# Expert weights: one VectorE instruction per row of 64 for three heads, the fourth head's product moved off ScalarE

**Profile.** How to read it: one execution, slowest core, us unless ns; L and a number is a source line. 1 busy time by engine, 2 the same in 40 slices (tenths; PEclk the granted TensorE clock), 3 DMA queues, 4 the chain that set the end, 5 groups by cost and what they waited for, 6 DMA issues and landing times. The chain is left out here.

```text
span 2227.7 us, 35893 instructions
## 1 busy us (share of the span) xinstructions
PE 2104.9 (94%) x14950; PEld 1526.9 (69%) x14950; DVE 1259.3 (57%) x2098; ACT 916.9 (41%) x2207; POOL 72.6 (3%) x111
## 2 busy tenths in 40 slices
PE   6999898799999999989999999999999999989999
PEld 5773454478867877734446788778878778775587
DVE  4356289363336788899999210544344454456663
ACT  3234334153424333599996432332232232333442
POOL 0000000000000000100000000000000000000122
PEclk9999898799999999999999999999999999999999
DMA  6020000112110111020003144321121121232001
GB/s 241 20 103 1 1 1 3 40 57 76 38 44 20 57 38 57 20 95 19 1 1 114 58 132 151 100 68 62 44 87 44 44 87 44 68 115 93 1 1 38
DMA packets 84872, 127.01 MB, mean 57 GB/s; under 512 B 6998, under 2 KB 48470, under 8 KB 84248
## 3 DMA queue, kind: packets, MB, share of 16 engines
q1 hardware_dynamic: 84712, 124.73, 16.9%
HBM read 109.77 MB, written 14.94 MB: 56 GB/s over the span
## 5 line engine op out<-in xcount | busy, mean ns | idle before, releaser
L1228 ACT ACTIVATE R<-bank 128x512 f32<-128x512 f32 (+3 forms) x157 | 93.0, 597 | 459.2 <-PE bank L909 332.2
L1473 ACT ACTIVATE R<-R 128x64 f32<-128x64 f32 x1024 | 248.5, 370 | 0.0
L909 PE MATMUL bank<-cth,wmh 128*128 128x512 f32 x512 | 207.9, 406 | 8.5 <-ACT arena L1574 7.3
L909 PE MATMUL bank<-cth,wml 128*128 128x512 f32 x512 | 202.2, 395 | 0.0
L909 PE MATMUL bank<-ctl,wmh 128*128 128x512 f32 x512 | 201.9, 394 | 0.0
L508 PE MATMUL bank<-XN,arena 128*128 128x512 f32 x320 | 150.5, 623 | 0.0
L909 PEld LDWEIGHTS bank<-cth,wmh 128*128 128x128 f32 x512 | 96.1, 188 | 37.7 <-issue 16.7
L508 PE MATMUL bank<-Y,arena 128*128 128x512 f32 x256 | 117.1, 603 | 0.0
L2233 DVE COPY Y<-bank 128x512 f32<-128x512 f32 x128 | 79.5, 682 | 60.8 <-PE bank L947 60.8
L508 PEld LDWEIGHTS bank<-XN,arena 128*128 128x128 f32 x320 | 62.3, 201 | 74.0 <-issue 73.4
L909 PEld LDWEIGHTS bank<-cth,wml 128*128 128x128 f32 x512 | 96.2, 188 | 22.2
(11 more groups left out here) (417 smaller groups left out, 4414.5 us busy)
## 6 DMA issues: line engine op xcount, KB each, us to landing
H<-in_ctxT SPq DMA_DIRECT2D x30, 512.0 KB, 5.1
arena<-in_L_attn_mlp_w SPq DMA_DIRECT2D x8, 1024.0 KB, 5.2
arena<-spill SPq DMA_DIRECT2D x32, 256.0 KB, 5.5
spill<-R SPq DMA_DIRECT2D x3, 2048.0 KB, 8.3
spill<-XN SPq DMA_DIRECT2D x3, 2048.0 KB, 8.3
arena<-in_L_ffn_Wg SPq DMA_DIRECT2D x4, 1024.0 KB, 7.5
arena<-in_L_ffn_Wu SPq DMA_DIRECT2D x4, 1024.0 KB, 5.2
arena<-in_L_ffn_Wd SPq DMA_DIRECT2D x4, 1024.0 KB, 5.4
```

The costliest lines, as they stand in the source:

```text
L909: last = mm(b[:, :].rearrange("p (a c) -> p a c", a=2), w_, c_[:, k, :, :], start=(k == 0 and n_ == 0), stop=(k == 3 and n_ == 2))
L1228: fn(dst, src, ACT.Copy).then_inc(act_bank_free, 1)
L1473: last = fn(EE[n % 3][:, a:a + 64], RC["Ey"][:, t, h, :], ACT.Copy, scale=RC["Ex"][:, t, h, 8 * j + x:8 * j + x + 1])
```

**Starting point.**

| what | value |
|---|---|
| time, median of three runs | 2225.07 us (2224.7 to 2225.98) |
| profiled execution: its own time, and span | 2229.75 us, 2227.7 us |
| busy in the span: TensorE, VectorE, ScalarE | 94%, 57%, 41% |
| 950 to 1000 us, busy: TensorE, VectorE, ScalarE | 41.50, 49.28, 45.45 us of 50 |
| 1050 to 1100 us, busy: TensorE, VectorE, ScalarE | 46.45, 46.93, 50.00 us of 50 |
| the product of VectorE (L2125), first and last start of 32 | 950.6 and 1196.2 us |

**Computes.**

```python
sc, ix = top_k(sim, 8)                       # per half: x keys, y keys
all_sc = sx[..., :, None] + sy[..., None, :]
scores, pk = top_k(all_sc.reshape(b, t, H, 64), 8)
w = einsum('btd,bthkd->bthk', hidden_states, down_embed[idx])
w = silu(w) * softmax(scores)
experts_states = einsum('bthk,bthkd->btd', w, up_embed[idx])
```

**Change tried.** ScalarE makes the products of three heads only (24 instructions instead of 32). For these three heads VectorE does comparison and product in one instruction per row of 64, with the threshold as a scalar per partition read from memory (24 instructions). For the fourth head VectorE makes comparison and factor Ex in one instruction per row, with two such scalars (8 instructions), and then multiplies by Ey over 128 x 512. The comparison and the product over 128 x 2,048 are gone. The fourth head's work stands ahead of the wait for ScalarE.

```diff
--- before.py
+++ after.py
@@ -1467,7 +1467,7 @@
                     act.wait_ge(S["c_fac"], n + 1)
                 if n >= 3:
                     act.wait_ge(S["c_mul"], n - 2)
-                for h in range(PH):
+                for h in range(PH - 1):
                     for x in range(8):
                         a = 512 * h + 64 * x
                         last = fn(EE[n % 3][:, a:a + 64], RC["Ey"][:, t, h, :], ACT.Copy,
@@ -2119,10 +2119,19 @@
                 xs = slice(8 * j, 8 * j + 8)
                 if n:
                     dve.wait_ge(S["c_p"], n)
-                step(v.tensor_tensor(tmp, RC["Tx"][:, t, :, xs].unsqueeze(3).to_broadcast([128, PH, 8, 64]),
-                                     RC["Ry"][:, t].unsqueeze(2).to_broadcast([128, PH, 8, 64]), ALU.is_gt))
+                own = PH - 1
+                for x in range(8):
+                    last = v.tensor_scalar(tmp[:, own, x, :], RC["Ry"][:, t, own, :], RC["Tx"][:, t, own, 8 * j + x:8 * j + x + 1],
+                                           RC["Ex"][:, t, own, 8 * j + x:8 * j + x + 1], ALU.is_lt, ALU.mult)
+                step(last)
+                step(v.tensor_tensor(tmp[:, own], tmp[:, own], RC["Ey"][:, t, own, :].unsqueeze(1).to_broadcast([128, 8, 64]), ALU.mult))
                 dve.wait_ge(S["c_ee"], n + 1)
-                v.tensor_tensor(flat, flat, EE[n % 3], ALU.mult).then_inc(S["c_mul"], 1)
+                for h in range(own):
+                    for x in range(8):
+                        a = 512 * h + 64 * x
+                        last = v.scalar_tensor_tensor(tmp[:, h, x, :], RC["Ry"][:, t, h, :], RC["Tx"][:, t, h, 8 * j + x:8 * j + x + 1],
+                                                      EE[n % 3][:, a:a + 64], ALU.is_lt, ALU.mult)
+                last.then_inc(S["c_mul"], 1)
                 dve.wait_ge(S["c_mul"], n + 1)
                 step(v.tensor_tensor(flat[:, 0:1024], flat[:, 0:1024], flat[:, 1024:2048], ALU.add))
                 pj = RC["pj"][:, t % 2, :]
```

**Effect.** The edit cost 3.7% of the run time.

The kernel became slower: 2308.1 us (2306.87 to 2311.13) against 2225.53 us before, both medians of four runs, a ratio of 1.0372 (95% interval 1.0354 to 1.039), that is +82.6 us. The profiled execution has a span of 2306.9 us, 79.2 us more than before.

What follows compares the result with a forecast made beforehand. ScalarE and VectorE were taken to bound the 32 steps almost evenly, VectorE alone after the change. About 8 steps at +2.6 us and 24 at +2.2 us gave +73 us, so 2295 us, range 2258 to 2312.

Steps and rivals of the forecast that it cites:

- ScalarE bounds the late steps by 0.44 us, VectorE the early ones: In the 32 steps: late ones take 8.12 us with ScalarE never idle; relieving it gives back at most 0.44 us.
- A 128x64 instruction comes every 0.137 us, a scalar read adds 0.063 us: On VectorE, short-instruction spacing plus one scalar read: about 0.20 us for each of 24 fused instructions, 4.8 us a step.
- The eight instructions with two scalars take 0.22 us each: Fourth head on VectorE: 0.26 us each by the same sum, taken as 0.22 us for faster streaming, 1.7 us together.
- VectorE gets 7.2 us for 4.57: VectorE's work per step: two large instructions go, 33 come, including 0.7 us for the 128x512 multiplication; +2.6 us.
- All of it on the path: VectorE then bounds every step: about 8 steps at +2.6 us and 24 at +2.2 us, together +73 us.
- The other side: On VectorE, scalar reads are hidden: 0.13 us a row, 4.9 us a step, about 2225 us; chance of same time 0.05.

**Why the prediction was right, and where its sizes were off.**

The main cause of the slowdown, 2308.1 us for 2225.53: the change adds 2.81 us to VectorE's work in each of 32 steps that VectorE then bounds, and 2.41 us of these are scalars read per partition. With constants in place of these scalars, and the same instructions in number, shape and order, the kernel took 2229.88 us. The fusion of three heads alone, with the fourth left as it was, took 2266.5 us; the fourth head's move from ScalarE to VectorE alone took 2266.87 us.

- *ScalarE bounds the late steps by 0.44 us, VectorE the early ones.* This held, though the wait was a little smaller than the sum had it: 22 waits, 0.44 us in most and some 0.24 us in the last ones, 8.3 us in all, where 24 times 0.44 us, 10.6 us, were taken off. With a quarter of ScalarE's products left out and VectorE untouched, a late step fell from 8.12 to 7.71 us and the kernel took 2216.78 us for 2225.14. The gain that stood open was some 8 us.
- *A 128x64 instruction comes every 0.137 us, a scalar read adds 0.063 us.* Both sizes held: with constants the fused instruction came every 0.136 us, with the scalar every 0.196 us. So a scalar's cost does not hide behind the instruction in front. There was some luck in both. The 0.137 us was the busy time for each of the MAX8 instructions, which read one tensor and stand in runs of eight. One such run took 1.10 us, so they came every (1.10 - 0.21) / 7 = 0.127 us, and the rest was the end of the run. The 0.063 us was the difference between two instructions of 128x512 that add from PSUM banks, of which the dearer one makes an addition more besides reading a scalar. The Trainium skill, "Vector Engine (DVE) Microarchitecture Reference", section 5.2, gives 1.0417 ns for a column and some 75 ns for an instruction; 64 columns would take 142 ns by this estimate, and the trace with constants roughly agrees, at 136 ns.
- *The eight instructions with two scalars take 0.22 us each.* They came every 0.223 us; with constants every 0.102 us, less than the fused ones' 0.136. The 0.034 us between these two is what half the streaming of 64 columns would save: an instruction over 2,048 columns took 2,292 ns and one over 1,024 took 1,225 ns, 1.04 ns a column, and 32 columns are 0.033 us. The Trainium skill, "VectorE: DVE Perf Modes", section "The perf-mode tier table", has `tensor_scalar`, an operation of one tensor with scalars, run in a 2x mode for float32 in SBUF, and `tensor_tensor`, one of two tensors, in 1x; the 0.034 us agree with that, though the fused instruction is another one that reads two tensors. The two scalars, 0.121 us, are more than the whole of the rest.
- *VectorE gets 7.2 us for 4.57.* This is the term that was mis-sized: it measured 7.45 for 4.64 us, +2.81 where +2.6 was forecast. Most of it is the eight instructions with two scalars, 1.90 us for 1.7: eight times 0.22 is 1.76, and the last of a run is paid at its full length, and a little more, where the next one waits for its result. The 24 fused ones, 4.83 us for 4.8, came out close only because 0.20 us for each was 0.004 us too much, which made up for most of the same end.
- *All of it on the path.* This held: the spacing of the early steps went from 7.11 to 9.92 us (+2.81), of most late ones from 8.12 to 10.52 us (+2.40, with the wait for ScalarE gone). In six of the last seven it went to 10.72 us, as a short sum of 128x1 in these steps had stood in the shadow of that wait. The 31 distances between the first and the last sum of heads went from 245.6 to 325.2 us, +79.6, where +73 was forecast. The forecast had taken off a little more, for scalars that might be cheaper from memory than from the banks; but the 0.063 us had been measured with a scalar in SBUF and only a tensor in the bank, and the reads here cost 0.060 us. The time, 2308.1 us, came out 13 us above the 2295 forecast, near the upper end of the range.
- *The other side, that scalars are read while the instruction in front still streams, and the time stays at about 2225 us.* This was ruled out by the spacing of 0.196 us for 0.136. The run with constants is what the kernel would then have cost: 2229.88 us, still 0.17% over the kernel before.

TensorE's granted clock was 0.81 to 1.00 in the 50 us windows of the stretch (0.93 to 1.00 before), on the mean between its levels of 1.2 and 2.4 GHz; TensorE was busy 33 to 41 us of 50 there and waited for VectorE in between. This cost nothing that can be seen: VectorE waited for no engine, and with the three heads fused alone the clock was 1.00 from 1000 to 1200 us while VectorE was busy 49 us of 50 all the same.

**What to carry to other kernels.**

Fusing two passes over a wide tile into one pass per row trades streamed columns for instructions: here two passes of 2,048 columns (4.64 us) became 32 short instructions and one of 512 columns (7.45 us). Price the new instructions by the spacing of short ones in the trace, count the last of a run at its full length where the next one waits for its result, and add each scalar read per partition as a term of its own, 0.06 us here, which for 64 columns is nearly half as much again. Before work is moved from one engine to another, read how long the second engine waits for the first: that wait, up to 0.44 us a step here, is all that the move can give.

**What the runs showed of the hardware.**

A scalar read per partition by VectorE cost 0.060 us in an instruction with one and 0.121 us in one with two, in full on the spacing of the instructions, with tensors and scalars in SBUF (128x64, 0.196 us for 0.136 and 0.223 us for 0.102). Two instructions of 128x512 with a tensor from PSUM, one with such a scalar and one without, differed by 0.063 us (749 and 686 ns). That is about the same, but these two differ in the operation too, so no run shows the scalar's cost alone at this length.

The constants alone do not tell whether the instruction with two scalars keeps its faster pace when it reads them from memory. A row of the kernel before speaks for it: at 128x512 such an instruction took 543 ns, and the 692 ns of one of two tensors, with 121 ns for two scalars and less 267 ns for half of 512 columns, give 546 ns by this estimate.

Even free scalars would not have paid here, and the reason is the fourth head. With constants, VectorE's part for the three fused heads was 1086.02 - 1082.64 = 3.38 us, for three quarters of 4.64 us, 3.48, before. The fourth head took 1082.64 - 1080.98 = 1.66 us for 1.16, as it got a multiplication that ScalarE had made before.
